# Four graph layers on one core: exponentials in PSUM, a ring of 16 gathered rows, and weights moved up by two ticks

## The chip, the core and the metric

One core of one Trainium2 chip runs the whole program. The metric is device time in microseconds (us), the median of several executions.

## The reference, cut to what matters

A network of four graph layers over 6250 nodes with 256 features and 100,000 edges sorted by target node. Each layer adds its output to x (layer 1 sums plain messages; layers 2 and 3 are attention over the edges of a node). Cut to the two attention layers' middle and layer 1's sum:

```
# layer 1
out = segment_sum(h[src] * norm[:, None], dst)
# layer 2, 8 heads of 32
scores = einsum('ehd,ehd->eh', q[dst], k[src] + ep[:, None, :]) * scale * ew[:, None]
m  = segment_max(scores, dst);  ex = exp(scores - m[dst])
out = segment_sum((ex / segment_sum(ex, dst)[dst])[:, :, None] * v[src], dst) @ Wo + bo
# layer 3, 8 heads of 32
alpha = leaky_relu(a_src[src] + a_dst[dst] + a_edge, 0.2)
m  = segment_max(alpha, dst);  ea = exp(alpha - m[dst])
out = segment_sum(xp[src] * (ea / (segment_sum(ea, dst)[dst] + 1e-16))[:, :, None], dst)
```

## The kernel before, in words

**The walk.** Nodes stand in 49 tiles of 128. The edges are walked in NS = 832 steps of 128 edges (one edge a partition); a step belongs to one node tile. For every step GpSimd gathers 128 rows of a table in HBM by the edges' source nodes (an indirect DMA that it issues itself, its indices in SBUF), and TensorE multiplies a 128x128 one-hot matrix (edge against node of the tile) with them and adds to one of four PSUM banks that stand for node tiles. ScalarE copies a bank to `acc` after each step and clears the bank that comes up. Tile, bank and slot of a step are numbers in a table; each engine loads them into registers, `IN_PE` = 4 steps at a time on TensorE (`offsets`, whose load is line 633).

**Ticks.** Each engine's program is written by `ticks` (line 68): a loop over blocks of U steps whose body is written out for each tick u. Work for step t that stands at "lag" a is done in tick t + a; `quad(it, u, a)` picks four steps at once, `group(it, u, tick, back)` picks 16 steps (a group, G). All engines run their instructions in the order written, and semaphores join them, so ticks set an order and not a time.

**Layer 1** (`layer1_edges`, line 643 on). GpSimd's gathers (line 678) go to a ring of R = 8 rows `l1_got`, one semaphore for each slot; a gather waits until the matmul (line 763) of 8 steps before is done. VectorE makes one-hot matrices by comparing `iota` with `drel`, in f32 (line 717) and bf16 (line 723); TensorE turns the bf16 ones (line 781), and rows and columns are stored in HBM for layers 2 and 3. TensorE also multiplies edge features (lines 771, 790).

**Layers 2 and 3** (`attention_edges`, line 966 on; "scored" is layer 2). The ring `got` has U = 32 rows (line 1084); four gathers wait together until the weights (line 1246) of the quad 32 steps earlier are done. In layer 2 the VectorE body holds, per quad: the key sum got + ep (line 1259, tick lag 7), two multiplications with the rows of q that TensorE put in PSUM (line 1272, lags 8 and 9; TensorE's products, line 1323, at lags 5 and 6), the reduction to logits (line 1277, lag 10), and the weights (line 1246, lag 34): got times `ex`. TensorE's sum (line 1302) stands at lag 40, ScalarE's copy and clear (lines 1395, 1353) at 41. In layer 3 there are no keys; the one-hot matrices are compared anew (line 1243) right ahead of the weights, the logits come from TensorE's bf16 products (line 1327), and the sum has lag 56.

**The maxima of a group** (`maxima`, and `group` on TensorE and ScalarE) are a chain through three engines, 16 steps at a time: logits ready (6), masked (line 1145, tick 7), turned by TensorE (line 1332, tick 7), two scans (lines 1151, 1155, ticks 8 and 9), end values summed by TensorE (line 1335, tick 10), heads and carry (line 1166 on, tick 11), start values by TensorE (line 1339, tick 11), `ini` (tick 12), the full scans (lines 1193, 1198, tick 13), turned back (line 1344, tick 13), rise (line 1206, tick 14), its exponential `drop` on ScalarE (line 1380, tick 14), diagonal (line 1211) and the subtraction from the logits (line 1217), both tick 15, the factor's matmul on TensorE (line 1348, tick 15), `ex` = exp of the logits on ScalarE (line 1385, tick 0 of the next), and the factor `fac` on VectorE (line 1222, tick 1), with which a bank is scaled (line 1234, tick 8).

```
1245  wgt[...] <- got[:, slot:slot + 4, first:] * ex[:, slot // G, ...] (broadcast over 33 columns of a head)
```

`ex` and `lg` lie in SBUF; in layer 2 they are parts of the large tile `xr`, so the profile names them xr. `pb` and `px` are PSUM tiles in banks of their own.

**Ahead and between.** `run_flags` (line 926) makes run flags, stores them eight times to HBM (line 961) and waits for the stores (line 963); `load` (line 1426 on) follows. After layer 2's edges one load brings the kept rows x back into `xr`, then `recycle` clears semaphores, then a second load brings the feed-forward weights. Each `nc.Block` ends with a meeting of all engines.

## Time and profile before

| what | value |
|---|---|
| median of 3 runs | 5357.77 us (5353.85 to 5380.41) |
| the profiled execution's own time | 5348.71 us |
| its span in the profile | 5346.9 us |
| granted TensorE clock, mean | 0.838 |
| busy: PE, DVE, ACT, POOL | 3467.7, 3201.2, 2379.8, 2970.1 us |
| DMA | 754.20 MB, 141 GB/s over the span |

PE is TensorE's matmul, PEld its weight load, DVE is VectorE, ACT is ScalarE, POOL is GpSimd, SP the engine that only issues DMAs. A row of a group gives its busy time, the mean of one instruction in ns, and the idle time of the engine just before such instructions with what ended it ("issue" is idle time that no wait in the profile explains). Matmuls in f32 show as two records each.

### The profile page before, as it was taken

Reading aid. Unit: us, or ns where it says so; the run is one execution under the profiler, and the core shown is the slowest. Engines: PE = TensorE matmul, PEld = TensorE weight load, DVE = VectorE, ACT = ScalarE, POOL = GpSimd, SP = SyncE. Lnnn points to the kernel's source line nnn. Section 1 sums busy time; section 2 is a strip of 40 time slices with the busy share of each in tenths; the row PEclk is TensorE's granted clock in tenths of the full one; section 3 lists DMA queues with packets and bytes.
Section 4 is the critical chain, followed back from the end, with each engine's and each line's share of the span. In section 5 each row is a group of like instructions: output and inputs, shape, how many; then the busy total and the mean of one; then the engine's idle time right before and its main releaser. Section 6 shows DMA issues by size and latency. Waiting matters only on the chain. (4 is left out here: it accounts for less than half of the span.)

```text
span 5346.9 us, 90958 instructions
## 1 busy us (share of the span) xinstructions
PE 3467.7 (65%) x15000; PEld 2495.7 (47%) x15001; DVE 3201.2 (60%) x6949; ACT 2379.8 (45%) x6815; POOL 2970.1 (56%) x2869
## 2 busy tenths in 40 slices
PE   1042677777773877777777777489965777777750
PEld 0032455555552655545544455279953444444430
DVE  6434455555555568888888888352225555556649
ACT  2132445555552325555555555433333444444443
POOL 2144577777773046666666665220017777777736
PEclk9976888989896879899899998799986777777775
DMA  4321566666664266676666666100034444444431
GB/s 130 90 73 55 154 192 189 192 193 193 193 191 124 84 190 205 204 207 206 202 206 203 203 207 188 69 1 0 0 131 127 127 127 127 127 127 127 128 104 48
DMA packets 548133, 754.20 MB, mean 141 GB/s; under 512 B 203410, under 2 KB 421872, under 8 KB 547532
## 3 DMA queue, kind: packets, MB, share of 16 engines
q0 software_dynamic: 154832, 464.50, 30.7%
q1 hardware_dynamic: 393212, 288.80, 17.5%
q14 instruction: 67, 0.55, 0.0%
q8 instruction: 22, 0.36, 0.0%
HBM read 625.45 MB, written 129.11 MB: 141 GB/s over the span
## 5 line engine op out<-in xcount | busy, mean ns | idle before, releaser
L1302 PE MATMUL e_sum<-xr 128*128 128x264 f32 x3328 | 1278.9, 508 | 311.7 <-DVE e_sum L1234 122.4
L1084 POOL DMA_INDIRECT e_got<-t_kv,srct x832 | 912.9, 1097 | 510.8 <-DVE xr L1246 303.9
L1084 POOL DMA_INDIRECT e_got<-t_xp,srct x832 | 899.0, 1080 | 253.6 <-issue 253.6
L1395 ACT ACTIVATE acc<-e_sum x1664 | 647.3, 389 | 814.9 <-PE e_sum L1302 711.8
L678 POOL DMA_INDIRECT l_got<-t,srct x832 | 832.4, 1001 | 253.6 <-issue 151.2
L1302 PEld LDWEIGHTS e_sum<-xr 128*128 128x128 f32 x3328 | 699.3, 237 | 510.7 <-issue 417.1
L763 PE MATMUL l_sum<-l_got,l_sel 128*128 128x256 f32 x1664 | 638.0, 473 | 294.3 <-DMA l_got<-t,srct 245.1
L1323 PE MATMUL e_pq<-acc,xr 128*128 x1664 | 512.8, 438 | 118.6 <-DVE xr L1272 103.7
L811 ACT ACTIVATE acc<-l_sum x832 | 319.5, 384 | 539.0 <-PE l_sum L763 522.2
L763 PEld LDWEIGHTS l_sum<-l_got,l_sel 128*128 128x128 f32 x1664 | 289.2, 216 | 454.9 <-issue 448.0
L1323 PEld LDWEIGHTS e_pq<-acc,xr 128*128 128x128 f32 x1664 | 356.5, 222 | 243.2 <-issue 182.3
L1259 DVE TENSOR_TENSOR xr<-e_got,xr 128x1024 f32<-128x1024 f32 x208 | 252.7, 1215 | 167.9 <-DMA e_got<-t_kv,srct 167.8
L731 DVE CAST l_turned<-l_pr 128x512 bf16<-128x512 f32 x208 | 143.9, 692 | 330.6 <-PE l_pr L781 312.4
L1353 ACT ACTIVATE e_sum<-xr 128x264 f32 (+1 forms) x836 | 328.3, 393 | 15.0 <-POOL xr L1080 14.8
L1353 ACT ACTIVATE e_sum<-e_zeros 128x264 f32 (+1 forms) x836 | 327.1, 392 | 7.1 <-POOL e_zeros L1080 7.0
L797 ACT ACTIVATE l_sum<-l_zeros 128x256 f32 (+1 forms) x836 | 319.5, 382 | 11.4 <-POOL l_zeros L674 11.4
L1272 DVE TENSOR_TENSOR xr<-xr,e_pq 128x512 f32<-128x512 f32 x416 | 276.6, 674 | 13.0 <-PE e_pq L1323 6.7
L598 PE MATMUL p_pj_t<-ident,p_pj_z 128*128 128x128 f32 x392 | 82.3, 295 | 301.3 <-ACT p_pj_z L571 299.7
L1246 DVE TENSOR_TENSOR xr<-e_got,e_ex 128x1056 f32<-128x1056 f32 x208 | 261.4, 1257 | 0.0
L1246 DVE TENSOR_TENSOR xr<-e_got,xr 128x1056 f32<-128x1056 f32 x208 | 258.7, 1244 | 0.0
L1277 DVE TENSOR_REDUCE xr<-xr 128x32 f32<-128x1024 f32 x208 | 250.8, 1206 | 0.2
L1080 POOL MEMSET e_zeros<- 128x264 f32 x1 | 0.3, 318 | 431.6 <-POOLq L1976 431.6
(304 smaller groups left out, 5825.7 us busy)
## 6 DMA issues: line engine op xcount, KB each, us to landing
e_selt<-one_hot_rows SPq DMA_DIRECT2D x416, 128.0 KB, 2.2
l_ef<-in_edge_attr_dram SPq DMA_DIRECT2D x832, 32.0 KB
one_hot_rows<-l_turned SPq DMA_DIRECT2D x208, 128.0 KB
one_hot_columns<-l_selb SPq DMA_DIRECT2D x208, 128.0 KB
e_selb<-one_hot_columns SPq DMA_DIRECT2D x208, 128.0 KB, 3.0
l_got<-t,srct POOLq DMA_INDIRECT x832
layer_edge_part<-l_ep SPq DMA_DIRECT2D x52, 256.0 KB
xr<-layer_edge_part SPq DMA_DIRECT2D x52, 256.0 KB, 2.7
```

Of the source, the lines that this page charges most:

```text
L678: pool.indirect_dma_start(got[:, t % R, :], None, table, bass.IndirectOffsetOnAxis(k.src[:, t:t + 1], 0)).then_inc(s_got[t % R], 16)
L763: nc.tensor.matmul(banks[:, ds(at[0][u % IN_PE], D)], sel[:, u % 8, :], got[:, u % R, :], start=False, stop=True, skip_group_check=True).t ...
L797: clear = lambda at: nc.scalar.activation(banks[:, at], zeros[:, :], ACT.Copy).then_inc(s_clear, 1)
L811: nc.scalar.activation(k.acc[:, ds(slot, D)], banks[:, ds(last, D)], ACT.Copy).then_inc(s_acc, 1)
L1084: pool.indirect_dma_start(got[:, t % U, :], None, table, bass.IndirectOffsetOnAxis(k.src[:, t:t + 1], 0)).then_inc(s_got[t % U // 4], 16)
L1246: nc.vector.tensor_tensor(wgt[:, slot % RING:slot % RING + 4, :].rearrange("p s (h c) -> p s h c", h=H), got[:, slot:slot + 4, first:].rea ...
L1259: nc.vector.tensor_tensor(prod[:, slot % 8:slot % 8 + 4, :].rearrange("p s (h c) -> p s h c", h=H), got[:, slot:slot + 4, 0:D].rearrange(" ...
L1272: nc.vector.tensor_tensor(two, two, pq[:, m * 512:m * 512 + 2 * D], ALU.mult).then_inc(s_mul, 1)
L1302: nc.tensor.matmul(banks[:, ds(own_bank[0][a % IN_PE], AW)], sel[:, a % RING, :], wgt[:, a % RING, :], start=False, stop=True, skip_group_ ...
L1323: last = nc.tensor.matmul(pq[:, 2 * n * D // 2:2 * n * D // 2 + D], one_hot, k.acc[:, ds(tile + AW, D)], start=True, stop=True)
L1353: clear = lambda at: nc.scalar.activation(banks[:, at], zeros[:, :], ACT.Copy).then_inc(s_clear, 1)
L1395: nc.scalar.activation(k.acc[:, ds(slot, AW)], banks[:, ds(last, AW)], ACT.Copy).then_inc(s_acc, 1)
```

## The change

The exponentials `ex` move to a PSUM bank of their own; to make room `pb` and `px` share one bank, and the factor's matmul on TensorE moves from tick 15 to tick 0 of the next group and waits for the subtraction, not for the diagonal. Layer 1's ring has 16 rows, and two rows share a semaphore, so that the wait for the even row is for both. In layer 2 (`SOON` = 2) the maxima chain and the weights stand two ticks earlier, the two multiplications one tick (lags 7 and 8), the reduction two (lag 8), ScalarE's copy of the one-hot columns and SP's load of them two; key sum, TensorE's row products and sum, and the scaling of a bank stay. TensorE loads eight steps' registers at once. The flags' stores are waited for only ahead of the statistics before layer 1, and the flags' tile is kept until then. The kept rows are loaded together with the feed-forward weights, after the semaphores are cleared.

```diff
@@ -33 +33 @@
-IN_ACT, IN_PE = 4, 4
+IN_ACT, IN_PE = 4, 8
@@ -647 +647 @@
-    U, R = 2 * G, 8
+    U, R = 2 * G, 16
@@ -677 +677 @@
-                                            ).then_inc(s_got[t % R], 16)
+                                            ).then_inc(s_got[t % R // 2], 16)
@@ -759 +759 @@
-                        pe.wait_ge(s_got[u % R], 16 * fills(it, u, U, R) + k.seen[u % R])
+                        pe.wait_ge(s_got[u % R // 2], 32 * fills(it, u, U, R) + k.seen[u % R // 2])
@@ -818 +818 @@
-    for n in range(R):
-        k.seen[n] += 16 * (NS // R)
+    for n in range(R // 2):
+        k.seen[n] += 32 * (NS // R)
@@ -923 +923 @@
-def run_flags(nc, k):
+def run_flags(nc, k, keep):
...
-        sb = lambda name, shape, dt=F32: c.enter_context(nc.sbuf_tensor(name, shape, dt))
-        keys = [sb(f"rf_k{n}", [R, S, P]) for n in range(3)]
-        flags = sb("rf_f", [R, S, RW])
-        s_ld, s_v, s_st = (c.enter_context(nc.semaphore(n)) for n in ("rf_ld", "rf_v", "rf_st"))
+        flags = keep.enter_context(nc.sbuf_tensor("rf_f", [R, S, RW], F32))
+        keys = [c.enter_context(nc.sbuf_tensor(f"rf_k{n}", [R, S, P], F32)) for n in range(3)]
+        s_ld, s_v = (c.enter_context(nc.semaphore(n)) for n in ("rf_ld", "rf_v"))
@@ -959 +958 @@
-                                 flags[:, :, :]).then_inc(s_st, 16)
-                sp.wait_ge(s_st, 16 * H)
+                                 flags[:, :, :]).then_inc(k.s_runs, 16)
@@ -972 +970 @@
-    LATE, RING = (8, 16) if scored else (24, 32)
+    LATE, RING, SOON = (8, 16, 2) if scored else (24, 32, 0)
@@ -991 +989 @@
-            lg, ex = part_of_room(2, FW), part_of_room(2, FW)
+            lg = part_of_room(2, FW)
...
-            lg, ex = sb("lg", [P, 2, FW]), sb("ex", [P, 2, FW])
+            lg = sb("lg", [P, 2, FW])
@@ -1010 +1008 @@
-        banks, pq, pb, px = ps("sum", BANKS * 512), ps("pq", 1024), ps("pb")[:, 0:P], ps("px")
+        banks, pq, pm = ps("sum", BANKS * 512), ps("pq", 1024), ps("pm")
+        pb, px, ex = pm[:, 0:P], pm[:, P:512], ps("ex")[:, 0:2 * FW].rearrange("p (a n) -> p a n", a=2)
@@ -1032 +1031 @@
+            u = u + SOON
@@ -1057 +1057 @@
-                    if scored and (q := quad(it, u, U - 8)):
+                    if scored and (q := quad(it, u, U - 10)):
...
-                    if g := group(it, u, 1, 0):
+                    if g := group(it, u - SOON, 1, 0):
@@ -1222 +1222 @@
-                    if g := group(it, u, LATE % G, 2 + LATE // G):
+                    if g := group(it, u - SOON, LATE % G, 2 + LATE // G):
@@ -1233 +1233 @@
-                    if q := quad(it, u, U + 2):
+                    if q := quad(it, u, U + 2 - SOON):
...
-                            dve.wait_ge(s_ex, it * 2 + (u - 2) // G - 1)
+                            dve.wait_ge(s_ex, it * 2 + (u - 2 + SOON) // G - 1)
@@ -1263 +1263 @@
-                        if scored and (q := quad(it, u, 8 + m)):
+                        if scored and (q := quad(it, u, 7 + m)):
...
-                    if scored and (q := quad(it, u, 10)):
+                    if scored and (q := quad(it, u, 8)):
@@ -1342 +1342 @@
-                    if g := group(it, u, 15, 1):
-                        pe.wait_ge(s_stat, stat(g[0], "diag"))
+                    if g := group(it, u, 0, 2):
+                        pe.wait_ge(s_stat, stat(g[0], "subtract"))
@@ -1358 +1358 @@
-                    if scored and (q := quad(it, u, U + 1)):
+                    if scored and (q := quad(it, u, U - 1)):
...
-                        act.wait_ge(s_selb[n], 16 * (it * 2 + (u - U - 1) // G + 1))
+                        act.wait_ge(s_selb[n], 16 * (it * 2 + (u - U + 1) // G + 1))
@@ -1829 +1829 @@
-        run_flags(nc, k)
...
+        k.s_runs = c.enter_context(nc.semaphore("runs_kept"))
+        s01 = c.enter_context(ExitStack())
+        run_flags(nc, k, s01)
...
-        s01 = c.enter_context(ExitStack())
@@ -1852 +1852 @@
+        with nc.Block() as block:
+            @block.sync
+            def _(sp):
+                sp.wait_ge(k.s_runs, 16 * H)
@@ -1918 +1922 @@
-        load(nc, "ldx", [(xrv, k.x_dram.ap())])
@@ -1929 +1932 @@
-            load(nc, "ld3", [(wot[:, :, :], rows_of(wo)), (bot[:, :], spread(bo)), (wf1t[:, :, :], rows_of(wf1)),
+            load(nc, "ld3", [(xrv, k.x_dram.ap()), (wot[:, :, :], rows_of(wo)), (bot[:, :], spread(bo)), (wf1t[:, :, :], rows_of(wf1)),
```

## Rows read from the trace of the kernel before

**Rows 1.** Windows, layers 1 to 3: PE, PEld, DVE, ACT, POOL busy; clock, DMA share, GB/s

```profile
570.20:1660.40 1090.20, 808.13 (x3744) 564.51 (x3744) 561.17 (x1246) 550.40 (x1669) 832.44 (x832) 0.89 0.67 190
1908.60:3370.70 1462.10, 1041.77 (x3744) 730.44 (x3744) 1195.88 (x2081) 779.76 (x2190) 912.87 (x832) 0.90 0.68 201
3986.30:5186.40 1200.10, 823.94 (x2912) 522.37 (x2912) 689.52 (x1664) 563.68 (x1774) 898.97 (x833) 0.73 0.44 122
```

**Rows 2.** Groups of lines, whole span: count, busy us, mean ns, idle before and releasers

```profile
L1084 POOL DMA_INDIRECT e_got<-t_kv,srct x832 | 912.9, 1097 | 510.8 <-DVE xr L1246 303.9 <-issue 206.9
L1084 POOL DMA_INDIRECT e_got<-t_xp,srct x832 | 899.0, 1080 | 253.6 <-issue 253.6
L678 POOL DMA_INDIRECT l_got<-t,srct x832 | 832.4, 1001 | 253.6 <-issue 151.2 <-PE l_sum L763 102.4
```

**Rows 3.** Timeline, layer 1, GpSimd: start, duration, idle before

```profile
1003.53 0.94 POOL L678 DMA_INDIRECT l_got<-t,srct  x1 [0.30 <-PE l_sum L763]
1004.78 0.95 POOL L678 DMA_INDIRECT l_got<-t,srct  x1 [0.30 <-issue]
```

**Rows 4.** Timeline, layer 3, GpSimd and VectorE

```profile
4019.38 1.49 POOL L1084 DMA_INDIRECT e_got<-t_xp,srct  x1 [0.30 <-issue]
...
4604.09 0.95 POOL L1084 DMA_INDIRECT e_got<-t_xp,srct  x1 [0.30 <-issue]
...
4617.63 1.25 DVE L1246 TENSOR_TENSOR xr<-e_got,e_ex 128x1056 f32<-128x1056 f32 x1
4617.67 2.04 POOL L1084 DMA_INDIRECT e_got<-t_xp,srct  x1 [0.30 <-issue]
...
4622.11 0.69 DVE L1243 TENSOR_TENSOR xr<-iota,drel 128x512 f32<-128x512 f32 x1
4622.51 1.11 POOL L1084 DMA_INDIRECT e_got<-t_xp,srct  x1 [0.30 <-issue]
4622.72 1.25 DVE L1246 TENSOR_TENSOR xr<-e_got,e_ex 128x1056 f32<-128x1056 f32 x1
...
5122.77 2.03 POOL L1084 DMA_INDIRECT e_got<-t_xp,srct  x1 [0.30 <-issue]
```

**Rows 5.** Groups of lines, layer 2, window 2100 to 3300, VectorE

```profile
L1259 DVE TENSOR_TENSOR xr<-e_got,xr 128x1024 f32<-128x1024 f32 x173 | 210.1, 1215 | 133.6 <-DMA e_got<-t_kv,srct 133.5
L1166 DVE COPY e_heads<-e_px 8x64 f32<-8x64 f32 x44 | 9.2, 210 | 44.8 <-PE e_px L1335 44.8
```

**Rows 6.** Timeline, layer 2, VectorE and GpSimd

```profile
2607.84 1.23 DVE L1246 TENSOR_TENSOR xr<-e_got,xr 128x1056 f32<-128x1056 f32 x1
2609.34 0.94 POOL L1084 DMA_INDIRECT e_got<-t_kv,srct  x1 [2.19 <-DVE xr L1246]
...
2618.68 1.23 DVE L1259 TENSOR_TENSOR xr<-e_got,xr 128x1024 f32<-128x1024 f32 x1 [3.34 <-DMA e_got<-t_kv,srct]
2620.04 1.28 DVE L1272 TENSOR_TENSOR xr<-xr,e_pq 128x512 f32<-128x512 f32 x2
```

**Rows 7.** Round trips: two of layer 3's timeline, ScalarE's group in layer 2's window

```profile
4609.12 0.33 PE L1332 MATMUL e_pb<-ident,e_lg 128*128 128x128 f32 x1 [1.95 <-DVE e_lg L1145]
4621.90 0.17 DVE L1222 TENSOR_SCALAR e_fac<-e_px 128x8 f32<-128x8 f32 x1 [2.14 <-PE e_px L1348]
...
L1385 ACT ACTIVATE xr<-xr 128x128 f32<-128x128 f32 x43 | 13.3, 309 | 44.0 <-DVE xr L1217 44.0
```

**Rows 8.** Timeline, flags' stores, and loads after layer 2

```profile
204.47 16.80 SPq L961 DMA_DIRECT2D runs<-rf_f  x8
229.42 0.41 SPq L1426 DMA_DIRECT2D w0t<-in_L_gnn_weight_dram  x1
...
3371.14 0.33 SPq L1426 DMA_DIRECT2D xr<-rows_kept  x1
3390.60 0.38 SPq L1426 DMA_DIRECT2D wot<-in_L_gnn_Wo_dram  x1
...
3403.58 6.96 PE L1471 MATMUL fgfp<-shift,wf1t 128*128 128x1 f32 x32 [33.53 <-PEq L1422]
```

## The prediction

> **What bounds the kernel now.** I read the busy time of the three edge layers first, then the groups of lines, then timelines of single microseconds inside each layer. [Rows 1]: layer 1 takes 1090.2 us, layer 2 1462.1 us and layer 3 1200.1 us, 3752 of 5346.9 us. [Rows 2]: in layer 3 GpSimd issues 832 gathers, 899.0 us busy and 253.6 us idle, 1152.6 us together; none of its idle time is a wait on another engine. In layer 1 the sum is 832.4 + 253.6 = 1086.0 us. So the issue of gathers bounds both: 0.95 us a gather and 0.30 us between two, 1.25 us, wherever nothing disturbs it. The 102.4 us that the group puts down to TensorE are no loss. [Rows 3] show it: a gather released by TensorE stands behind 0.30 us of idle time, exactly as one put down to issue.
>
> Layer 3's mean gather is 1080 ns, not 946. [Rows 4] show why. The gather at 4617.67 starts 0.04 us behind the start of VectorE's weights (L1246, got times ex), takes 2.04 us and ends at 4619.71, which is 0.83 us behind that multiply's end at 4618.88. The gather at 4622.51 starts inside the one-hot compare L1243, which ends at 4622.80, and it ends at 4623.62, 0.82 us behind it; L1246, which starts at 4622.72, no longer touches it. A gather that starts under a VectorE instruction with two operands in SBUF is held until that ends. I went through every gather longer than 0.97 us: in layer 3, 118 end 0.82 us behind an L1246 (first and last in [rows 4]) and lose 86 us; 65 behind an L1243 lose 22 us.
>
> Layer 2 is a loop of several engines. [Rows 1]: VectorE 1196 of 1462 us busy, TensorE 1042. In the steady stretch of 1200 us (43.4 groups of 16 steps at 27.7 us) VectorE waits 133.6 us ahead of L1259 for gathered rows and 44.8 us ahead of L1166 for TensorE [rows 5]: 3.1 and 1.0 us a group, some 0.5 us smaller waits beside them, so about 23.1 us of work. [Rows 6] show the loop. L1246 ends at 2609.07; GpSimd, which waited 2.19 us for it, starts 0.27 us later; the rows of its four gathers are what L1259 waits 3.34 us for, until 2618.68: 9.6 us from release to use.
>
> **Part by part.**
>
> *Exponentials in PSUM.* L1246 then has one SBUF operand and no longer holds a gather. Layer 3: up to 86 us. Some gathers that it would have held now meet an L1243 instead: 65 hits today lose 22 us, and at the share of time that 0.69 us in some 5.2 us is, I reckon up to 110 hits of 0.34 us, 37 us. So 86 - 15 = 71 us. Next to become late would be the release of ring slots by L1246, which today never stops GpSimd (its idle is all issue, [rows 2]). The gather at 4604.09 is the last of its group; the 17th after it reuses a slot that the L1246 at 4622.72 frees at 4623.97 [rows 4]. At 1.25 us a gather it would start at 4625.34, so 1.4 us of slack stay. Layer 2 loses 126 us to held gathers (1097 - 946 ns, [rows 2]), but 109 of them end behind L1259, which stays; 16 us of slack, no term. The multiply's own time: L1272 with one operand in PSUM takes 0.68 us for 512 elements [rows 6], L1243 with both in SBUF 0.69 [rows 4]; I take zero, ends -0.02 and +0.07 us an instruction. ScalarE's exponential of 0.31 us waited about 1 us for its input each time [rows 7]: zero.
>
> The rule on ports: the Trainium skill, "SBUF — State Buffer", section "Who interferes with whom", says that an instruction with two SBUF inputs contends with a GpSimd instruction that reads SBUF, but infers from a probe that a tensor_tensor does not stall descriptor generation. By that inference layer 3 would gain nothing; here the held gathers of [rows 4] speak against it. The same skill, "VectorE: DVE Perf Modes", section on the TRN2 errata, gives PSUM sources 120 cycles fixed against 58 for SBUF. By it the 416 multiplies would cost some 27 us more, an estimate; the two compared rows do not show it.
>
> *Layer 1's ring of 16, two rows to a semaphore.* GpSimd is never held back by the ring beyond its 0.30 us [rows 3], so zero. TensorE now does the even row with the odd one, 1.25 us later, which costs about 1 us once. It also moves L717 and L723, the two compares that hold gathers there: (1001 - 946) x 832 = 46 us today. By how their starts lie against the gathers' they may hold fewer or more: 0 in the sum, ends -45 and +35 us.
>
> *Eight registers.* Halves TensorE's register loads. TensorE bounds no layer, 1042 of 1462 us busy where it is fullest [rows 1]; that idle time hides the loads. Zero; -15 us at best, 0 at worst.
>
> *Layer 2 moved up.* Weights, last multiply and dot now follow in one tick, and the order between two keys is weights, multiply, dot, key, multiply, instead of weights, dot, key, multiply, multiply. The release of a ring slot comes one multiply (0.6 us) and two ticks earlier against its use. The worst window, from the weights of tick 12 to the key of tick 3, held 6.2 us of work; it now holds rise, multiply, dot, diagonal, subtraction, factor, key, multiply, weights, multiply, dot: about 6.9 us, and the waits below fall into it. So the 3.1 us of DMA wait shrink to 0 to 0.6 us. What comes instead:
> - Instructions that follow their own input. L1272 starts 0.13 us behind the end of L1259 in [rows 6], where independent ones overlap by 0.08 ([rows 4], L1246 behind L1243): 0.21 us. Four new pairs multiply-dot and one key-multiply: 1.05 us a group.
> - Three round trips to TensorE that lose their filler. TensorE's turn of the logits takes 0.33 us from its release [rows 7]; with hand-over some 0.45 us, and the overlap lost: 0.5 us at the first scan, 0.4 us at the start values. The factor (L1348) now waits for the subtraction and stands behind three sums and two row products since the last turn, and behind ScalarE's evictions, held by the drop exponential: 1.5 us. Its wait in layer 3 was 2.14 us [rows 7], the upper end; 0.4 the lower.
> - The wait for TensorE ahead of L1166 (1.0 us) goes, since only one sum stands before its matmul now instead of three sums and two products.
> So 23.1 + 1.05 + 0.5 + 0.4 + 1.5 = 26.55 us against 27.7: 1.1 us x 52 groups = 57 us. Between a group where nothing is gained (27.7) and one with a short factor trip (25.8): 0 to 99 us. SP's loads of one-hot columns move with their users, nine ticks ahead as before, and no longer stand in one tick with the rows': zero.
>
> *Factor in layer 3*: one sum later, up to 1.2 us; hidden by VectorE's waits for rows and by the 1.4 us of slack above. If that cover is gone GpSimd waits.
>
> *Flags' store.* [Rows 8]: eight stores issued from 204.47 for 16.8 us, the next load at 229.42, so 7.8 us of waiting go. The loads queue behind the same stores: I take 4 us, ends 2 and 8, less 0.4 for a new block.
>
> *One load for two.* The rows' load starts at 3371.14, the weights' at 3390.60, TensorE at 3403.58 [rows 8]: 32.4 us. Together they are bounded by their bytes, some 27 us: 5 us, ends 0 and 9.
>
> **Sum.** 71 + 57 + 4 + 5 = 137 us. The profiled execution took 5348.71 us, so 5212 us. It lay 9 us under the median shown (5357.77), so I say 5215.
>
> **Rivals.**
> - *A, as forecast:* 5215. Chance 0.66.
> - *B, layer 2 trades one wait for another:* the three trips eat what the DMA wait gives, the group stays at 27.7 us: 5215 + 57 = 5272. For it: TensorE is 71% busy and in order. 0.16.
> - *C, slower:* the trips to TensorE in layer 2, each at the 2.14 us of [rows 7] with TensorE behind and no window to hide them: 3 x 2.14 + 1.05 = 7.5 us added, 3.9 removed, +3.6 x 52 = 187 us; 5349 + 187 - 71 - 9 = 5456. It decides from 2.1 us more a group on. Against it: TensorE has 8 idle us a group to catch up. 0.05.
> - *D, the port is not freed* (the operand's place does not matter to the gathers): layer 3 keeps its 71 us, 5286. The two gathers of [rows 4] speak against it. 0.03.
> - *E, layer 1's 102.4 us are real* [rows 2]: 5215 - 102 = 5113. [Rows 3] speak against it. 0.03.
> - *F, layer 3's ring release becomes late* with the later factor; GpSimd waits 1 us a group: 5215 + 52 = 5267. 0.07.
>
> About 0.5%, 27 us, is what a measurement of this kernel can tell from no change. A, B, D, E and F are faster by more, but two of B, D and F together with layer 1's bad end would not be: faster 0.90, same 0.06, slower 0.04. The range takes A with its ends (layer 2 at 99, layer 1 at -30: down to 5140) and B, D and F with a part of layer 1's: 5140 to 5305.
>
> **What would show it.** Layer 3: gathers near 1.0 us mean, none ending behind an L1246, and layer 1130 us. Layer 2: about 1405 us, L1259's wait under 40 us, waits ahead of the first scan and of the factor (L1222) that were not there. Layer 1: 1090 us within the ends. Wrong if layer 3's gathers still take 1080 ns, if GpSimd waits for L1246 in layer 3, if layer 2's TensorE waits exceed the DMA wait they replace, or if L1246 itself takes clearly longer than 1.25 us.

## The result: 1.3% slower

The changed kernel takes 5426.57 us (median of 4 runs, 5423.2 to 5430.81), the kernel before 5355.81 us beside it (4 runs, 5342.8 to 5380.41): ratio 1.0126, 95% interval 1.0109 to 1.0144. The profiled execution took 5430.81 us, its span is 5429.0 us, its mean granted clock 0.817. The prediction said 5215 us, with a range of 5140 to 5305. The ratios here and below are those on record; they are not the quotient of the two medians, from which they can differ by 0.0015.

The windows of the three layers in the profile after, columns as in [rows 1]:

```profile
568.60:1653.00 1084.40, 734.43 (x3743) 571.31 (x3744) 563.28 (x1246) 549.74 (x1668) 823.99 (x832) 0.89 0.68 191
1903.00:3527.30 1624.30, 1173.40 (x3744) 763.32 (x3744) 1227.76 (x2080) 774.95 (x2189) 832.08 (x833) 0.82 0.61 181
4143.40:5268.20 1124.80, 826.57 (x2912) 517.46 (x2912) 684.84 (x1664) 567.43 (x1773) 818.30 (x833) 0.72 0.47 131
```

Taken from a layer's first clear to its last, as here, the kernel before had 1089.4, 1461.7 and 1199.7 us. So layer 1 gave 5 us, layer 3 gave 75 us, and layer 2 took 163 us more. The rest moved by 1.3 us or less in each stretch: 568.6 us ahead of layer 1 (569.9), 250.0 between layers 1 and 2 (249.4), 616.1 between 2 and 3 (616.0), 160.8 behind (160.9). Together that is the 82 us between the two spans.

The gathers and the factor in the groups of lines, whole span, beside [rows 2]:

```profile
L1084 POOL DMA_INDIRECT e_got<-t_kv,srct x832 | 832.1, 1000 | 745.7 <-DVE xr L1246 537.3 <-issue 208.4
...
L678 POOL DMA_INDIRECT l_got<-t,srct x832 | 824.0, 990 | 253.8 <-issue 182.4 <-PE l_sum L763 71.3
L1084 POOL DMA_INDIRECT e_got<-t_xp,srct x832 | 818.3, 984 | 257.7 <-issue 247.3 <-DVE xr L1246 10.4
...
L1222 DVE TENSOR_SCALAR e_fac<-e_pm 128x8 f32<-128x8 f32 x104 | 17.3, 167 | 397.5 <-PE e_pm L1348 397.5
```

Layer 3's mean gather fell from 1080 to 984 ns: (1080 - 984) x 832 = 80 us. Layer 2's mean fell from 1097 to 1000 ns as well, and GpSimd only waited longer for slots (537.3 us for L1246 against 303.9). Most of that fall comes with the longer groups and not with the exponentials' place: in e3, which has the exponentials in PSUM and layer 2's old ticks, the mean is 1079 ns. The last row holds the loss. VectorE stood 397.5 us ahead of 104 factors; 231.6 us of it are in layer 2, where the kernel before has 1.5, and 165.9 in layer 3 (before 82.5), where the issue of gathers sets the pace.

VectorE's groups in layer 2, window 2100 to 3300, as [rows 5]:

```profile
L1259 DVE TENSOR_TENSOR xr<-e_got,xr 128x1024 f32<-128x1024 f32 x157 | 191.3, 1218 | 0.2
L1151 DVE TENSOR_TENSOR_SCAN xr<-e_flags,e_pm 128x128 f32<-128x128 f32 x39 | 16.4, 421 | 16.4 <-PE e_pm L1332 16.4
L1166 DVE COPY e_heads<-e_pm 8x64 f32<-8x64 f32 x39 | 7.9, 202 | 0.0
L1183 DVE TENSOR_TENSOR e_ini<-e_pm,smask 128x32 f32<-128x32 f32 x39 | 7.5, 192 | 51.1 <-PE e_pm L1339 51.1
L1222 DVE TENSOR_SCALAR e_fac<-e_pm 128x8 f32<-128x8 f32 x40 | 6.7, 167 | 180.8 <-PE e_pm L1348 180.8
```

The waits for rows (133.6 us) and ahead of L1166 (44.8) are gone, as forecast; 180.8 us ahead of the factor, 51.1 ahead of the start values and 16.4 ahead of the first scan stand in their place. From the first L1222 of the layer's steady part to its last, a group now takes 30.72 us, before 27.62. VectorE's busy part of it is 23.61 us, before 22.97.

**What the factor waits for.** Timeline of the profile after, one group:

```profile
2706.99 0.71 PE L1302 MATMUL e_sum<-xr 128*128 128x264 f32 x2
...
2707.61 0.20 DVE L1206 TENSOR_SCALAR e_rise<-e_chain,xr 8x1 f32<-8x1 f32 x1
...
2707.94 0.20 ACT L1380 ACTIVATE e_drop<-e_rise 8x1 f32<-8x1 f32 x1 [5.51 <-DVE e_rise L1206]
...
2708.13 0.39 ACT L1395 ACTIVATE acc<-e_sum  x1
...
2708.41 0.39 ACT L1353 ACTIVATE e_sum<-xr 128x264 f32 x1
...
2708.93 0.71 PE L1302 MATMUL e_sum<-xr 128*128 128x264 f32 x2 [1.24 <-ACT e_sum L1353]
...
2709.70 0.27 DVE L1217 TENSOR_TENSOR xr<-xr,e_pm 128x128 f32<-128x128 f32 x1
...
2710.23 2.07 PE L1323 MATMUL e_pq<-acc,xr 128*128 x4 [0.59 <-issue]
...
2712.09 1.09 PE L1302 MATMUL e_sum<-xr 128*128 128x264 f32 x2
...
2712.97 1.24 PE L1323 MATMUL e_pq<-acc,xr 128*128 x4
...
2714.14 0.38 PE L1348 MATMUL e_pm<-e_diag,xr 8*128 8x8 f32 x2
...
2714.56 0.17 DVE L1222 TENSOR_SCALAR e_fac<-e_pm 128x8 f32<-128x8 f32 x1 [4.58 <-PE e_pm L1348]
```

Read it backwards. The factor's matmul needs only the subtraction, which ends at 2709.97, but it runs at 2714.14, behind two pairs of row products and a sum. Three things in the rows go with that lateness. The sum at 2708.93 stood 1.24 us for a bank whose clear (L1353) stands on ScalarE behind the drop exponential, which waited 5.51 us for the rise. Behind the sum, 0.59 us of issue lie ahead of the products; TensorE's load of eight registers (L633) runs there, from 2709.07 to 2709.83. Then four products take 2.07 us, where at full clock they take 1.03.

The clock in windows of that stretch, profile after (columns as in [rows 1]):

```profile
2706.90:2709.70 2.80, 1.45 (x5) 0.59 (x4) 2.77 (x5) 1.19 (x5) 1.43 (x2) 1.00 0.54 145
2710.20:2713.40 3.20, 3.17 (x8) 2.53 (x9) 0.00 (x0) 2.48 (x8) 1.90 (x2) 0.50 0.83 251
```

TensorE is busy for 1.45 of the 2.80 us ahead; then the granted clock is 0.50, the lower of its two levels (1.2 GHz), in a stretch in which VectorE does nothing but wait for it. This is not one group alone: over the first 1.3 us behind the subtraction's end the mean clock lies under 0.75 in 45 of 46 groups of this profile, and in none of the kernel before.

### The profile page after: what moved, and what is told of

It reads as the page before. It is cut to its first block and busy times, and to the rows that moved or that the text cites. A ratio compares the mean times of both kernels' runs of the same rounds, so it can differ in the third digit from the quotient of the medians.

```text
span 5429.0 us, 90053 instructions
## 1 busy us (share of the span) xinstructions
PE 3533.0 (65%) x15000; PEld 2532.7 (47%) x15001; DVE 3231.4 (60%) x6949; ACT 2378.9 (44%) x6815; POOL 2800.3 (52%) x2869
## 5 line engine op out<-in xcount | busy, mean ns | idle before, releaser
L1302 PE MATMUL e_sum<-xr 128*128 128x264 f32 x3328 | 1339.9, 523 | 288.6 <-ACT e_sum L1353 188.5
L1084 POOL DMA_INDIRECT e_got<-t_kv,srct x832 | 832.1, 1000 | 745.7 <-DVE xr L1246 537.3
L1084 POOL DMA_INDIRECT e_got<-t_xp,srct x832 | 818.3, 984 | 257.7 <-issue 247.3
L763 PE MATMUL l_sum<-l_got,l_sel 128*128 128x256 f32 x1664 | 582.5, 457 | 361.7 <-DMA l_got<-t,srct 329.3
L1323 PE MATMUL e_pq<-acc,xr 128*128 x1664 | 571.6, 476 | 138.7 <-DVE xr L1272 102.4
L1246 DVE TENSOR_TENSOR xr<-e_got,e_ex 128x1056 f32<-128x1056 f32 x416 | 517.3, 1244 | 0.0
L763 PEld LDWEIGHTS l_sum<-l_got,l_sel 128*128 128x128 f32 x1664 | 308.6, 219 | 442.5 <-issue 426.7
L1323 PEld LDWEIGHTS e_pq<-acc,xr 128*128 128x128 f32 x1664 | 375.7, 237 | 291.0 <-issue 224.9
L1353 ACT ACTIVATE e_sum<-xr 128x264 f32 (+1 forms) x836 | 327.1, 392 | 15.3 <-POOL xr L1080 15.2
L1353 ACT ACTIVATE e_sum<-e_zeros 128x264 f32 (+1 forms) x836 | 326.8, 391 | 7.1 <-POOL e_zeros L1080 7.0
L1272 DVE TENSOR_TENSOR xr<-xr,e_pq 128x512 f32<-128x512 f32 x416 | 282.0, 679 | 14.4
L1259 DVE TENSOR_TENSOR xr<-e_got,xr 128x1024 f32<-128x1024 f32 x208 | 253.4, 1218 | 14.0 <-DMA e_got<-t_kv,srct 13.6
L1222 DVE TENSOR_SCALAR e_fac<-e_pm 128x8 f32<-128x8 f32 x104 | 17.3, 167 | 397.5 <-PE e_pm L1348 397.5
```

The source lines that it names most:

```text
L763: nc.tensor.matmul(banks[:, ds(at[0][u % IN_PE], D)], sel[:, u % 8, :], got[:, u % R, :], start=False, stop=True, skip_group_check=True).t ...
L1084: pool.indirect_dma_start(got[:, t % U, :], None, table, bass.IndirectOffsetOnAxis(k.src[:, t:t + 1], 0)).then_inc(s_got[t % U // 4], 16)
L1246: nc.vector.tensor_tensor(wgt[:, slot % RING:slot % RING + 4, :].rearrange("p s (h c) -> p s h c", h=H), got[:, slot:slot + 4, first:].rea ...
L1272: nc.vector.tensor_tensor(two, two, pq[:, m * 512:m * 512 + 2 * D], ALU.mult).then_inc(s_mul, 1)
L1302: nc.tensor.matmul(banks[:, ds(own_bank[0][a % IN_PE], AW)], sel[:, a % RING, :], wgt[:, a % RING, :], start=False, stop=True, skip_group_ ...
L1323: last = nc.tensor.matmul(pq[:, 2 * n * D // 2:2 * n * D // 2 + D], one_hot, k.acc[:, ds(tile + AW, D)], start=True, stop=True)
```

## Experiments

Each kernel ran beside the kernel before, four executions each (e4 eight, e8 nine). T1, T2 and T3 are the theories that an expectation sets against each other. In the table, "group" is layer 2's time for 16 steps from the starts of L1222, the waits are VectorE's, in us a group, and the clock is the mean over the same stretch. The last two columns are layer 3 and its mean gather.

| kernel | time, us | ratio, interval | layer 2 | group | wait L1222 | L1183 | rows | clock | layer 3 | gather |
|---|---|---|---|---|---|---|---|---|---|---|
| before | 5355.81 | | 1461.7 | 27.62 | 0 | 0 | 3.10 | 0.91 | 1199.7 | 1080 |
| after | 5426.57 | 1.0126 (1.0109-1.0144) | 1624.3 | 30.72 | 4.52 | 1.31 | 0 | 0.83 | 1124.8 | 984 |
| e1_fac_late | 5251.80 | 0.9782 (0.9765-0.9798) | 1451.8 | 27.28 | 0 | 0.31 | 0.31 | 0.88 | 1120.9 | 985 |
| e2_factor_15 | 5300.76 | 0.9874 (0.9857-0.9890) | 1502.9 | 28.36 | 2.64 | 0.63 | 0 | 0.84 | 1112.4 | 976 |
| e3_no_move | 5272.73 | 0.9825 (0.9808-0.9842) | 1459.9 | 27.56 | 0.37 | 0 | 2.56 | 0.88 | 1129.2 | 990 |
| e4_move_alone | 5384.66 | 1.0039 (1.0026-1.0051) | 1503.9 | 28.44 | 2.68 | 0.66 | 0 | 0.84 | 1196.1 | 1075 |
| e5_both | 5272.63 | 0.9827 (0.9808-0.9846) | 1469.3 | 27.71 | 0 | 0.47 | 0.29 | 0.85 | 1112.9 | 976 |
| e6_no_move_fac_late | 5252.09 | 0.9802 (0.9768-0.9835) | 1455.6 | 27.47 | 0 | 0 | 2.93 | 0.89 | 1116.0 | 979 |
| e7_drop_behind | 5283.00 | 0.9839 (0.9820-0.9858) | 1488.8 | 28.08 | 2.06 | 0.60 | 0 | 0.90 | 1112.1 | 975 |
| e8_in4_ring8 | 5382.64 | 1.0029 (1.0018-1.0040) | 1579.7 | 29.84 | 3.86 | 0.87 | 0 | 0.87 | 1120.5 | 985 |
| e9_late_drop | 5251.66 | 0.9815 (0.9789-0.9840) | 1451.7 | 27.33 | 0 | 0.39 | 1.48 | 0.90 | 1116.4 | 981 |
| e10_late_drop_in4 | 5245.97 | 0.9814 (0.9784-0.9844) | 1450.4 | 27.31 | 0 | 0.31 | 1.47 | 0.88 | 1113.1 | 977 |
| e11_no_move_late_drop_in4 | 5242.68 | 0.9800 (0.9774-0.9827) | 1452.2 | 27.37 | 0 | 0 | 2.98 | 0.91 | 1113.5 | 977 |
| e12_drop_in4 | 5284.56 | 0.9870 (0.9846-0.9894) | 1497.5 | 28.25 | 2.24 | 0.65 | 0 | 0.87 | 1111.8 | 975 |

Ratios are each against the kernel before in the same batch (its medians there were 5365.47 for e1 to e4, 5367.19 for e5 to e8 and 5353.26 for e9 to e12), so compare kernels of different batches by the ratio. The columns from "layer 2" on are read from one profile of each kernel.

**e1: the factor taken later on VectorE**, all else as in the change.

```diff
-                    if g := now(1, 0, 2):
+                    if g := now(5, 0, 2):
```

> The changed kernel (5427 us; layer 2 at 30.9 us a group of 16 steps, 4.5 us of them VectorE's wait for the factor's matmul ahead of L1222) with one edit: VectorE takes the factor four ticks later, behind a key and a weights multiply. Theory 1 (the factor's round trip, without filler, is the whole loss): the wait ahead of L1222 falls under 0.5 us a group, the group to 26.8 to 27.3 us, the time to 5235 us (5215 to 5260). Theory 2 (the move itself, by its dependent pairs and TensorE's lateness, is the loss): the waits only go elsewhere, the time stays over 5400 us. Theory 3 (TensorE's lower granted clock in layer 2 sets the pace): over 5400 us, TensorE busy over 85% of layer 2.

5251.8 us: in Theory 1's range, and 175 us under the changed kernel. VectorE's groups in layer 2, window 2100 to 3300:

```profile
L1272 DVE TENSOR_TENSOR xr<-xr,e_pq 128x512 f32<-128x512 f32 x351 | 238.5, 679 | 68.3 <-PE e_pq L1323 61.1
L1259 DVE TENSOR_TENSOR xr<-e_got,xr 128x1024 f32<-128x1024 f32 x176 | 213.5, 1213 | 13.3 <-DMA e_got<-t_kv,srct 13.3
L1234 DVE TENSOR_TENSOR e_sum<-e_sum,e_fac 128x264 f32 x44 | 19.4, 442 | 34.0 <-PE e_sum L1302 32.4
...
L1222 DVE TENSOR_SCALAR e_fac<-e_pm 128x8 f32<-128x8 f32 x44 | 6.9, 156 | 0.0
```

Nothing waits ahead of L1222, and the place of that one wait is what made the change slow. Theory 3, that the lower clock sets the pace, is out as well: behind the subtraction the clock is still 0.50 in all 46 groups, and the group takes 27.28 us. TensorE's late products show ahead of L1272 instead, 68.3 us in this window, but VectorE has its key sum to do first.

**e2: TensorE's factor back at tick 15**, still waiting for the subtraction.

```diff
-                    if g := group(it, u, 0, 2):
+                    if g := group(it, u, 15, 1):
                         pe.wait_ge(s_stat, stat(g[0], "subtract"))
```

> The changed kernel with the factor's matmul on TensorE back in its old tick, one tick earlier, so ahead of one sum and one pair of row products, still waiting for the subtraction. Theory 1: the wait ahead of L1222 falls from 4.5 to 1 to 1.5 us a group, the time to 5270 us (5240 to 5310). Theory 2: over 5400 us. Theory 3: over 5400 us.

One pair of products and one sum fewer stand ahead of the factor; the wait falls by 1.9 us, to 2.64, and the group by 2.36. The time, 5300.76, lies in Theory 1's range, but the wait is well over the 1 to 1.5 us that it named. So the tick by which the matmul was moved cost 2.36 x 52 = 123 us of the 163.

**e3: layer 2 at its old ticks**, exponentials in PSUM and the late factor matmul kept.

```diff
-    LATE, RING, SOON = (8, 16, 2) if scored else (24, 32, 0)
+    LATE, RING, SOON = (8, 16, 0) if scored else (24, 32, 0)
```

(and the lags of the loads, products and reduction back with it)

> The changed kernel without layer 2's move (SOON = 0 and the old lags), with the exponentials in PSUM and the factor one tick later. Theory 1 (the factor's lateness costs wherever nothing fills it): a wait of 1.5 to 2.5 us ahead of L1222, layer 2 at 28 to 28.7 us a group, 5290 us (5270 to 5330). Theory 2 (the move is the loss): layer 2 as before at 27.7, 5270 us. The two are near each other here; the wait ahead of L1222 tells them apart.

Group 27.56 us, time 5272.73. Theory 1 missed: its wait of 1.5 to 2.5 us is 0.37, and the numbers are Theory 2's. With e1 this says that neither part makes the loss alone. The late matmul costs little at the old ticks, and the move costs little once the factor is taken late. The same late matmul costs only 0.37 us of waiting here, since at the old ticks VectorE has work between the subtraction and the factor. Without the move the rest of the change is 1.75% faster than the kernel before.

**e4: the move alone**, exponentials back in SBUF and the factor's matmul at its old place behind the diagonal; the ring, the registers, the flags and the load stay changed.

```diff
-            lg = part_of_room(2, FW)
+            lg, ex = part_of_room(2, FW), part_of_room(2, FW)
...
-                    if g := group(it, u, 0, 2):
-                        pe.wait_ge(s_stat, stat(g[0], "subtract"))
+                    if g := group(it, u, 15, 1):
+                        pe.wait_ge(s_stat, stat(g[0], "diag"))
```

> The changed kernel with the exponentials back in SBUF, the maxima's PSUM tiles in two banks and the factor's matmul at its old place and old wait (the diagonal); layer 2's move stays. Layer 3 is as before (1200 us). Theory 1: the wait ahead of L1222 under 0.7 us a group, layer 2 at 26.8 to 27.3 us a group, 5310 us (5290 to 5335). Theory 2: layer 2 at 30 us a group or more, 5450 us or more.

5384.66 us, neither theory. The move costs (28.44 - 27.62) x 52 = 43 us even with the matmul at its old place: the factor is waited for 2.68 us, because its filler is gone (with eight registers a load, which e8 prices). The wait is that of e2 (2.64), where the matmul waits for the subtraction at the same tick, so what it waits for makes no difference that shows; its tick does. Layer 3 is back at 1196.1 us and 1075 ns: 147 of its gathers end 0.82 us behind the weights' multiply and lose 96 us, where the changed kernel has none. e2 has the factor's matmul at the old tick as well and keeps layer 3's gain (1112.4 us), so the gain belongs to the exponentials' place.

**e5: e1 and e2 together**, both edits as above.

> The changed kernel with the factor taken by VectorE four ticks later, as in e1, and TensorE's factor matmul one tick earlier, as in e2. T1 (the cost was only VectorE's waiting for the factor): with the factor taken late nothing waits for the matmul, so its place no longer matters: 5255 us (5240 to 5275), layer 2's group 27.3 us as in e1. T2 (the later matmul costs TensorE time by itself): e2 gained 126 us, of which a part must show here too: 5230 us or less. T3 (a matmul that waits for the subtraction ahead of the row products delays them): 5280 us or more, waits ahead of L1272 up from 1.5 us a group.

5272.63 us, inside T1's range, and a group of 27.71, over T1's 27.3: between T1 and T3. VectorE waits 2.02 us a group ahead of L1272 (1.53 in e1). With the factor taken late, the earlier matmul is no help and rather a hindrance, probably since it holds the products behind it until the subtraction.

**e6: e3 with the factor taken late.**

> Layer 2 at its old ticks (e3), and the factor taken four ticks later. In e3 the factor was waited for 0.37 us a group, and rows 2.6 us. T1 (the loop release, gather, rows, weights bounds layer 2 at the old ticks): that wait only moves to the rows' wait: 5270 us (5260 to 5280), so the move together with a late factor is worth some 20 us over it. T2 (VectorE's work bounds): 0.37 x 52 = 19 us less, 5253.

Group 27.47 us, the rows' wait up from 2.56 to 2.93: the wait taken from the factor went to the rows, as T1 says. The time, 5252.09, is T2's number, but the ratio's interval (0.9768 to 0.9835) holds both, and layer 2 itself gave only 4 us. The 20 us by which T1 put e1 ahead are not there: 1451.8 against 1455.6 us in layer 2.

**e7: ScalarE's drop behind the eviction and clear** of its tick, the rest of the change as it is.

```diff
@@ -1376 +1376 @@
-                    if g := group(it, u, 14, 1):
...
-                        nc.scalar.activation(drop[:, :], rise[:, :], ACT.Exp).then_inc(s_drop, 1)
@@ -1397 +1393 @@
                         clear(ds(clean, AW))
+                    if g := group(it, u, 14, 1):
...
+                        nc.scalar.activation(drop[:, :], rise[:, :], ACT.Exp).then_inc(s_drop, 1)
```

> The changed kernel, with ScalarE's drop exponential written behind the eviction and clear of its tick, not ahead of them. In the changed kernel's timeline the sum at tick 13 waits 1.24 us for a bank that ScalarE clears late, since the clears stand behind the drop, which waits for the rise; products and factor follow that sum. T1 (that hold is a part of the factor's 4.5 us): the wait ahead of L1222 falls by about 1 us to 3.3 to 3.7, layer 2 by 0.8 to 1.2 us x 52 = 40 to 60 us, 5375 us (5360 to 5395). T2 (the factor waits for TensorE's own work behind it, the hold is slack): 5427 within 10, wait unchanged.

T1's kind but more than twice its size: the wait falls from 4.52 to 2.06 us, the group by 2.64, the time to 5283.00, far under T1's 5360 to 5395. Timeline of the same place in e7:

```profile
2700.80 1.13 PE L1323 MATMUL e_pq<-acc,xr 128*128 x4
...
2702.02 0.27 DVE L1217 TENSOR_TENSOR xr<-xr,e_pm 128x128 f32<-128x128 f32 x1
...
2702.14 0.71 PE L1302 MATMUL e_sum<-xr 128*128 128x264 f32 x2 [0.22 <-ACT e_sum L1353]
...
2702.68 1.03 PE L1323 MATMUL e_pq<-acc,xr 128*128 x4
...
2703.64 0.38 PE L1348 MATMUL e_pm<-e_diag,xr 8*128 8x8 f32 x2
...
2704.06 0.17 DVE L1222 TENSOR_SCALAR e_fac<-e_pm 128x8 f32<-128x8 f32 x1 [1.77 <-PE e_pm L1348]
```

Windows around it, e7:

```profile
2699.60:2702.10 2.50, 2.32 (x10) 1.41 (x8) 2.47 (x6) 0.88 (x3) 1.52 (x2) 0.92 0.77 234
2702.10:2704.10 2.00, 1.96 (x9) 1.50 (x10) 0.23 (x2) 1.69 (x5) 1.39 (x3) 1.00 0.81 235
```

With the bank cleared in time, one pair of products is done ahead of the subtraction's end, and TensorE is busy for 2.32 of the 2.50 us ahead and 1.96 of the 2.00 behind it at full clock. The mean clock of layer 2's steady part rises from 0.83 to 0.90, and TensorE's busy time for the same work falls from 22.3 to 20.7 us a group.

No run sets the clock, but the groups of e7 differ in it. In 10 of 46 the clock is low behind the subtraction, and no sum is held for a bank there. One of them:

```profile
2673.75 0.27 DVE L1217 TENSOR_TENSOR xr<-xr,e_pm 128x128 f32<-128x128 f32 x1
...
2675.05 1.57 PE L1323 MATMUL e_pq<-acc,xr 128*128 x4
...
2676.55 0.38 PE L1348 MATMUL e_pm<-e_diag,xr 8*128 8x8 f32 x2
...
2676.97 0.17 DVE L1222 TENSOR_SCALAR e_fac<-e_pm 128x8 f32<-128x8 f32 x1 [2.95 <-PE e_pm L1348]
```

The instructions between subtraction and factor are the same as above, one sum and one pair of products. The wait is 2.97 us in the mean of these 10 groups and 1.78 us in the 36 at full clock. So in e7 a low clock costs 1.2 us of wait, and of the 2.46 us that e7 took off, some 1.55 (4.52 - 2.97) belong to the bank and what stood behind it, the rest to the clock. That a held bank brings the low clock is not shown: in e10, whose bank is on time, the clock is 0.50 behind the subtraction in all 46 groups, and in e8 (next) the sum waits some 1.3 us for its bank in every group and the clock is full in 11 of 46. What brings it stays open.

**e8: four registers a load, and eight rows in layer 1's ring.**

```diff
-IN_ACT, IN_PE = 4, 8
+IN_ACT, IN_PE = 4, 4
...
-    U, R = 2 * G, 16
+    U, R = 2 * G, 8
```

> Two small parts undone in the changed kernel: TensorE loads four registers at once again, and layer 1's ring has 8 rows again (two to a semaphore stay). Layer 1 and layer 2 are read apart. T1 (neither matters): layer 1 within 3 us of 1084, layer 2's group 30.7 within 0.3, 5427 within 15. T2 (the load of eight registers, the 0.59 us ahead of the products between subtraction and factor, is a part of the factor's wait): layer 2 20 to 30 us faster, wait ahead of L1222 0.3 to 0.5 us a group shorter. T3 (the longer ring is what took 5 us off layer 1): layer 1 back at 1089.

T2's mechanism, somewhat stronger: wait 0.66 us shorter, group 0.88 us, layer 2 45 us. Not all of it is the load's own time. In the 35 of 46 groups at the low clock the wait is 4.27 us, 0.25 under the changed kernel's; in the other 11, at full clock, it is 2.75 us, and the changed kernel has the low clock in all groups but one. In the traces TensorE's load takes 763 ns at the median for eight registers and 505 ns for four. Layer 1 took 1087.5 us, gathers 994 ns; the twelve profiles with a ring of 16 lie between 1075.6 and 1087.0 us, the kernel before at 1089.4. T3's number came back, but it points to a few us for the longer ring at most: these are single profiles of several batches, and one with the ring of 16 (e1) lies within 0.5 us of it.

**e9: e1 and e7 together.**

> The changed kernel with both mendings: the factor taken four ticks later (e1) and ScalarE's drop behind the eviction (e7). T1 (both mendings act on the one wait, so that the second finds it gone): 5250 us (5235 to 5262), layer 2's group 27.2 us as in e1, bound by VectorE's 23.5 and its waits for TensorE's row products. T2 (the held bank costs TensorE time that shows in the other waits too, L1272's 1.53 and L1234's 0.77 us): these halve, group 26.3, 5200 us.

T1: 5251.66 us, the ratio no better than e1's. The wait ahead of L1272 did fall, from 1.53 to 0.30 us, and the rows' wait rose from 0.31 to 1.48. The clock behind the subtraction is low in 20 of 46 groups; these take 27.36 us and the others 27.31, so where nothing waits for the factor the low clock costs nothing that shows.

**e10: e9 with four registers a load.**

> e9 with four registers a load again. T1 (with the factor late the loads are hidden beside VectorE): as e9 within 10 us. T2 (they lie on TensorE's chain to the row products): 10 to 25 us faster than e9, L1272's wait shorter.

T1: as e9 within the interval. With the factor taken late the load of eight costs nothing that shows.

**e11: e10 at layer 2's old ticks.**

> e10 with layer 2's ticks as before, so that e10 against this run is the move alone with every other hold mended. T1 (the move takes the rows' wait off once nothing takes its place): this run 5245 us, group 27.4, waits 2.9 us for rows; e10 20 to 50 us faster. T2 (the move only trades the rows' wait for others): both within 12 us.

T2: 27.31 us a group with the move, 27.37 without. VectorE's groups in layer 2, window 2100 to 3300, e10:

```profile
L1259 DVE TENSOR_TENSOR xr<-e_got,xr 128x1024 f32<-128x1024 f32 x176 | 213.6, 1214 | 64.5 <-DMA e_got<-t_kv,srct 64.5
L1234 DVE TENSOR_TENSOR e_sum<-e_sum,e_fac 128x264 f32 x44 | 19.4, 442 | 33.0 <-PE e_sum L1302 33.0
L1151 DVE TENSOR_TENSOR_SCAN xr<-e_flags,e_pm 128x128 f32<-128x128 f32 x44 | 18.5, 421 | 25.0 <-PE e_pm L1332 25.0
L1166 DVE COPY e_heads<-e_pm 8x64 f32<-8x64 f32 x44 | 8.9, 202 | 0.0
L1183 DVE TENSOR_TENSOR e_ini<-e_pm,smask 128x32 f32<-128x32 f32 x44 | 8.4, 192 | 13.7 <-PE e_pm L1339 13.7
```

The same of e11:

```profile
L1259 DVE TENSOR_TENSOR xr<-e_got,xr 128x1024 f32<-128x1024 f32 x175 | 212.5, 1215 | 131.5 <-DMA e_got<-t_kv,srct 131.5
L1234 DVE TENSOR_TENSOR e_sum<-e_sum,e_fac 128x264 f32 x44 | 19.1, 434 | 0.0
L1151 DVE TENSOR_TENSOR_SCAN xr<-e_flags,e_pm 128x128 f32<-128x128 f32 x44 | 18.2, 415 | 0.0
L1166 DVE COPY e_heads<-e_pm 8x64 f32<-8x64 f32 x43 | 9.0, 210 | 40.3 <-PE e_pm L1335 40.3
```

The move takes 67 us off the rows' wait and 40.3 off L1166; it puts 33.0, 25.0 and 13.7 us ahead of three other lines, and VectorE's busy time is 0.59 us a group longer (23.53 against 22.94), 26 us in this window. What it takes, 107 us, it gives back all but some 10 us (98 us). The five versions without a factor wait and with TensorE's factor matmul behind the products (e1, e6, e9, e10, e11) are all 1.8 to 2.2% under the kernel before, and their intervals can't be told apart; three have the move and two have not.

**e12: e7 with four registers a load.**

> The changed kernel with ScalarE's drop behind the eviction and four registers a load, the factor taken where the change takes it. e7 left a wait of 2.06 us ahead of L1222 with eight registers, of which in its timeline 0.2 us is a held bank, 0.7 the sum, 1.0 the two row products, 0.4 the factor's matmul. T1 (the registers' load lies beside the sum now): wait 1.9 to 2.1, 5280 us within 8. T2 (each part counts in full, 0.66 us by e8): wait 1.5 us, group 27.5, 5255 us.

Wait 2.24 us, group 28.25, time 5284.56: T1's time, with a wait a little over its 1.9 to 2.1 and far from T2's 1.5; the ratio (0.9870) is not under e7's. In the groups at full clock the wait is 1.78 us in e12 and in e7. So once the sum is on time the load of eight costs nothing that shows.

## Why the prediction was wrong

**The step that failed: the factor's round trip, 1.5 us with an upper end of 2.14.** It measured 4.52 us. The prediction named the queue on TensorE and ScalarE's evictions held by the drop, but priced them by the nearest wait in layer 3 [rows 7], where there are no row products. In the profile after, the timeline above gives its parts: 0.26 us from the subtraction's end to the first products, from there 1.86 to the sum, 0.88 to the next products, 1.17 to the factor's matmul and 0.42 to L1222, together 4.59. e2 shows what one tick of that queue is worth (1.9 us of wait), e7 the held bank with what follows it, the clock included (2.5), e8 the registers with the clock that came with them (0.7); they overlap and don't add. Even at its old tick the matmul is waited for 2.68 us after the move (e4), more than the upper end. e1 takes the whole wait away.

**The start values, 0.4 us**, measured 1.31 after and 0.31 to 0.47 in the runs with the move and the factor taken late: the size was right for a TensorE that isn't late. The first scan, 0.5, measured 0.42. VectorE's own work, +1.05 us, measured +0.64 in its busy time. The sum took 1.1 us a group where 27.7 - 26.55 is 1.15, which is 3 us and changes nothing. One of the prediction's own signs of being wrong came true: layer 2's waits for TensorE, 4.52 + 1.31 + 0.42 = 6.25 us a group, exceed the 3.1 us of the rows' wait that they replace.

**The rows' wait, to 0 to 0.6 us**, came out at 0 only because the group was longer. In e10, with no factor wait, 1.47 us came back. So the sum of 26.55 us would not have held with the factor right either: the best group of all twelve runs is 27.28. The trip from the release of a slot to use still takes 8.75 us in e10 (L1246 ends at 2701.75, L1259 starts at 2710.50 behind 1.42 us of waiting). Why both orders of layer 2 end at 27.3 to 27.4 us is left open; rival B's case, that it trades one wait for another, is what e10 and e11 show.

**Rival C had the mechanism and the place** (trips to TensorE in layer 2, no window to hide them): its 5456 us lie 30 us above the result. That nearness is in part luck, since it took three trips of 2.14 us, and they measured 4.52, 1.31 and 0.42. Its chance of 0.05 was too small. "TensorE has 8 idle us a group to catch up" was the ground for it, and was no ground: in the profile after, TensorE's idle time lies elsewhere in the group (2.65 us of it ahead of the logits' turn, L1332), and between 2710.20 and 2713.40, while VectorE waits, it is busy for 3.17 of 3.20 us.

**Eight registers, zero**, was wrong for the same reason: TensorE's idle time as a whole [rows 1] did not hide a load that stands behind a late sum and ahead of work that VectorE waits for. Taking it back gave 0.88 us a group, 45 us, in the change as made (e8), a part of it by the clock.

**Layer 3, 71 us, was right**, in size and mechanism: 75 us. Of its gathers over 0.97 us, none ends 0.82 us behind an L1246 any more; 98 end so behind an L1243 and lose 27 us, where up to 110 and 37 us were reckoned. Timeline of layer 3, profile after:

```profile
4701.37 0.69 DVE L1243 TENSOR_TENSOR xr<-iota,drel 128x512 f32<-128x512 f32 x1
4701.42 1.46 POOL L1084 DMA_INDIRECT e_got<-t_xp,srct  x1 [0.30 <-issue]
...
4710.72 1.25 DVE L1246 TENSOR_TENSOR xr<-e_got,e_ex 128x1056 f32<-128x1056 f32 x1
4710.76 0.95 POOL L1084 DMA_INDIRECT e_got<-t_xp,srct  x1 [0.30 <-issue]
```

The first gather starts under the compare, which ends at 4702.06, and ends 0.82 us behind that; the second starts 0.04 us behind an L1246 with its `ex` in PSUM and takes 0.95 us, where the same place took 2.04 [rows 4]. The Trainium skill, "SBUF — State Buffer", section "Who interferes with whom", lets an instruction with two SBUF inputs contend with GpSimd's reads of SBUF, which these rows bear out; its inference that a tensor_tensor does not stall descriptor generation they contradict. By the Trainium skill, "VectorE: DVE Perf Modes", section on the TRN2 errata, the PSUM operand would have added some 27 us, an estimate from its cycles. L1246 takes 1242 ns in layer 2 and 1246 in layer 3 with `ex` in PSUM, 1244 and 1257 with it in SBUF, so nothing of it shows here. Rival D is out. Rival F nearly so: the factor's wait in layer 3 rose by 1.6 us a group, to 3.2, and GpSimd, which never waited for L1246 there before, waited 10.4 us for it in all, 0.2 us a group where the rival had 1.

**Layer 2's gathers** were rightly given no term. In e3 those held by L1246 (47 before, with 16 us) are gone, those held by L1259 stay (109 us in both), and the layer takes 1459.9 us against 1461.7.

**The rest.** Layer 1 was put at zero with ends: it gave 5 us. Its gathers held by L717 and L723 lost 36 us where they had lost 46. Rival E is out. Flags' stores, timeline of the profile after:

```profile
204.49 16.80 SPq L960 DMA_DIRECT2D runs<-rf_f  x8
222.04 2.45 SPq L1426 DMA_DIRECT2D w0t<-in_L_gnn_weight_dram  x1
```

The next load is issued 7.4 us earlier than in [rows 8], but everything up to layer 1 is only 1.3 us shorter. The merged load takes 28.1 us from its issue at 3529.32 until TensorE starts at 3557.37, the two before 32.4 [rows 8]: 4.4 of 5 us, yet the stretch up to layer 3's start is as long as before (616.1 us against 616.0). Neither term can be judged from that. In the profiles of e1 to e12, whose code for these two stretches is the changed kernel's, the first lasts 566.5 to 575.9 us and the second 612.5 to 619.3 us, and terms of 4 and 5 us are lost in that.

## What to carry to other kernels

When work is moved up, price each wait that loses its filler by the queue that stands ahead of its producer at that place, instruction by instruction with that layer's durations (at the lower clock too, where it is granted), and not by a like wait elsewhere or by the producer's idle time as a whole. A small result that comes from a busy engine is taken as late as its user allows: here four ticks later, which cost nothing, were worth 3% of the changed kernel (e1), though hardly anything at the old ticks (e6). The move itself, with every wait of its making mended, was worth nothing (e10 against e11): a wait for rows that is taken off a loop of several engines came back ahead of other lines. And on an engine in order, a small instruction that waits for another engine (the drop) goes behind the work that others need.

## What the runs showed that was not expected

The price of a late bank was twice its wait: the bank's 1.24 us went, and the factor's wait fell by 2.46 (e7), of which some 1.55 go with the bank and the rest with the clock. In the group shown first, the four row products behind the late bank ran at a granted clock of 0.50 and took 2.07 us; in e7's first group they ran at 1.00 in 1.03 us. The low clock cost time only where VectorE waited behind it: 1.2 us of wait in such a group of e7, 1.5 in one of e8 (4.27 against 2.75), nothing that shows in e9.

Shorter gathers were worth their size only where their issue bounds the layer. In layer 3, 1080 to 984 ns gave 75 us. In layer 2, with the exponentials in PSUM and the old ticks (e3), they fell from 1097 to 1079 ns and the layer's time did not move by more than 2 us.
